# Whole-plane operations in a recurrence, x statistics between two products, and row sums of squares on ScalarE

## The edit

The operations of VectorE on four chunks become operations on whole planes (four chunks in one instruction), except the scans. GpSimd's chunk of each rotation goes to VectorE. ScalarE makes each pair of `turns` and `gain` as soon as its two tanhs are there; the square root, the absolute value and the cosine are one instruction each, the sine two. The transposes of tile t + 2 are made after the fourteenth piece of the projection of tile t + 1 and go into banks 4 to 7. The statistics of x stand between the sine and the cosine product. The columns' mean is taken out of `wout` and `b_out` once, at the start, on VectorE, so that y has mean zero; ScalarE sums the squares of y, GpSimd makes the scale of it, and one operation of VectorE scales and adds the residual. Bank and chunk numbers that follow from that are left out of the diff.

```diff
-        POOL_CHUNKS, DVE_CHUNKS = (0,), (1, 2, 3)
...
-        ORDER = (1, 5, 2, 6, 3, 7, 0, 4)
+
+
+        ORDER = tuple(range(HC))
...
+        TRANSPOSES_AFTER = 13
+        SPLIT_AT = 4
+        PARTS = (slice(0, 2), slice(2, 4))
...
-            def cross_products(t):
-
-                for c in POOL_CHUNKS:
-                    pool.wait_ge(gsin_done, KC * t + c + 1)
-
-                    wait(pool, h_done, 2 * KC * t)
-                    pool.tensor_tensor(cross[:, :, c], xh[:, :, c], both(turns, c), ALU.mult).then_inc(
-                        cross_pool_done, 1)
-
-            def back_cross_products(t):
-
-                for c in POOL_CHUNKS:
-                    pool.wait_ge(scan_done, 2 * (KC * t + c + 1))
-                    pool.tensor_tensor(cross[:, :, c], h[:, :, c], both(sin, c), ALU.mult).then_inc(
-                        back_pool_done, 1)
+                wait(pool, x1_ready, G * t)
+                after_wait(pool)
+                pool.tensor_scalar(y_sc[:, 0], y_ss[:], 1.0 / D, EPS, ALU.mult, ALU.add).then_inc(y_small, 1)
+                pool.wait_ge(y_small, t + 1)
+                pool.tensor_tensor(y_sc[:, 0], y_sc[:, 0], neg_half[:], ALU.pow).then_inc(y_scaled, 1)
             scale_x(0)
...
             def step(t):
-                cross_products(t)
-                if last(t):
-                    back_cross_products(t)
+                if not (isinstance(t, int) and t >= NT - 2):
+                    scale_x(t + 2)
                 if not first(t):
                     scale_y(t - 1)
-                if not (isinstance(t, int) and t >= NT - 2):
-                    scale_x(t + 2)
-                if not last(t):
-                    back_cross_products(t)
...
-            def transposes(t, js):
-                for j in js:
+            def transposes(t):
+                for j in range(G):
                     pe.wait_ge(xn_done, G * t + j + 1)
-                    evacuated(t - 1, len(RINGED) - 4 + j)
+                    if not (isinstance(t, int) and t < 3):
+                        pe.wait_ge(x1_ready, G * (t - 3) + j + 1)
                     for c in range(KC):
-                        mm = pe.transpose(psum[:, j, c * P:(c + 1) * P], xn[:, j, c * P:(c + 1) * P], ident[:])
+                        mm = pe.transpose(psum[:, OUT0 + j, c * P:(c + 1) * P], xn[:, j, c * P:(c + 1) * P],
+                                          ident[:])
                     mm.then_inc(transposed, 1)
...
                             pe.wait_ge(xt_lo_done, G * (t + 1))
+                        evacuated(t - 1, len(RINGED) - 4 + r)
...
+                    if r == TRANSPOSES_AFTER and not last(t):
+                        transposes(t + 1)
...
                 for j in js:
+                    if not (isinstance(t, int) and t > LAST - 2):
+
+                        pe.wait_ge(xt_lo_done, G * (t + 2) + j + 1)
...
-                        pe.wait_ge(h_done, 2 * KC * (t + 1))
+                        pe.wait_ge(h_done, 2 * t + 1)
...
+                        if j == 0 and k == KC:
+                            pe.wait_ge(h_done, 2 * t + 2)
...
             def step(t):
-                if not last(t):
-                    transposes(t + 1, (0, 1, 2))
                 if not first(t):
-                    out_project(t - 1, (0,))
-                if not last(t):
-                    transposes(t + 1, (3,))
-                if not first(t):
-                    out_project(t - 1, (1, 2, 3))
+                    out_project(t - 1)
                 if not last(t):
                     project_and_gates(t + 1)
...
-            def exps(t):
-                act.wait_ge(tanh_done, 2 * HC * (t + 1))
-                for c in range(KC):
-
-                    wait(act, fwd_mul_done, KC * t)
-                    act.activation(turns[:, c], tanh_a[:, c], ACT.Identity, bias=half_turn[:, c:c + 1],
-                                   scale=half_turn[:, c:c + 1]).then_inc(inc_done, 1)
-                for c in range(KC):
-
-                    wait(act, gcos_done, KC * t)
-                    act.activation(gain[:, c], tanh_a[:, c], ACT.Exp, bias=mag2_k[:, c:c + 1],
-                                   scale=mag2_k[:, c:c + 1]).then_inc(mag2_done, 1)
+                    if n % 2 == 1:
+                        exps(t, n // 2)
+                    if r == TRANSPOSES_AFTER and not last(t):
+                        xt_high(t + 1, range(G))
+
+            def exps(t, c):
+                act.wait_ge(tanh_done, 2 * HC * t + 4 * (c + 1))
+
+                wait(act, cross_done, t)
+                act.activation(turns[:, c], tanh_a[:, c], ACT.Identity, bias=half_turn[:, c:c + 1],
+                               scale=half_turn[:, c:c + 1]).then_inc(inc_done, 1)
+
+                wait(act, gcos_done, t)
+                act.activation(gain[:, c], tanh_a[:, c], ACT.Exp, bias=mag2_k[:, c:c + 1],
+                               scale=mag2_k[:, c:c + 1]).then_inc(mag2_done, 1)
             def mags(t):
                 for c in range(KC):
-                    wait(act, scan_done, 2 * (KC * (t - 1) + c + 1))
+                    wait(act, scan_done, 2 * KC * t)
                     act.activation(mag[:, c], tanh_a[:, c], ACT.Exp, bias=mag_k[:, c:c + 1],
                                    scale=mag_k[:, c:c + 1]).then_inc(mag_done, 1)
             def norm_roots(t):
-                for c in range(KC):
-
-                    act.wait_ge(z_done, KC * t + c + 1)
-                    act.activation(gain[:, c], gain[:, c], ACT.Sqrt, scale=-0.25).then_inc(norm_done, 1)
+
+                act.wait_ge(z_done, t + 1)
+                act.activation(gain[:], gain[:], ACT.Sqrt, scale=-0.25).then_inc(norm_done, 1)
             def sines(t):
-                for c in range(KC):
-                    act.wait_ge(frac_done, KC * t + c + 1)
-
-                    wait(act, back_mul_done, KC * t)
-                    act.activation(sin[:, c], frac[:, c], ACT.Sin, scale=-TWO_PI_SAFE).then_inc(sin_done, 1)
-                for c in range(KC):
-                    act.activation(cos[:, c], frac[:, c], ACT.Abs).then_inc(abs_done, 1)
-                for c in range(KC):
-                    act.wait_ge(abs_done, KC * t + c + 1)
-                    act.activation(cos[:, c], cos[:, c], ACT.Sin, bias=halfpi[:, 0:1],
-                                   scale=-TWO_PI_SAFE).then_inc(cos_done, 1)
-
-            def y_normalise(t):
-                for j in range(G):
-                    act.wait_ge(y_scaled, t + 1)
-                    act.activation(psum[:, OUT0 + j, :], psum[:, OUT0 + j, :], ACT.Identity,
-                                   bias=y_sc[:, 1, j:j + 1], scale=y_sc[:, 0, j:j + 1]).then_inc(y_normed, 1)
+                wait(act, back_mul_done, t)
+                for at, part in enumerate(PARTS):
+                    act.wait_ge(frac_done, len(PARTS) * t + at + 1)
+                    act.activation(sin[:, part], frac[:, part], ACT.Sin, scale=-TWO_PI_SAFE).then_inc(sin_done, 1)
+                act.activation(cos[:], frac[:], ACT.Abs).then_inc(abs_done, 1)
+                act.wait_ge(abs_done, t + 1)
+                act.activation(cos[:], cos[:], ACT.Sin, bias=halfpi[:, 0:1],
+                               scale=-TWO_PI_SAFE).then_inc(cos_done, 1)
+
+            def y_squares(t, js=range(G)):
+                for j in js:
+                    act.wait_ge(out_done, G * t + j + 1)
+                    if j == 0:
+
+                        wait(act, y_scaled, t)
+                        act.wait_ge(gain_done, min(t + 2, NT) if isinstance(t, int) else t + 2)
+                    act.activation(tanh_x[:, j], out_bank(t, j), ACT.Square,
+                                   accum_out=y_ss[:, j:j + 1]).then_inc(y_stats, 1)
...
             def step(t):
-                if not last(t):
-                    xt_high(t + 1, (0, 1, 2))
-                exps(t)
-                if not last(t):
-                    xt_high(t + 1, (3,))
+                mags(t)
                 norm_roots(t)
                 sines(t)
-                mags(t)
+                if not first(t):
+                    y_squares(t - 1, range(3))
                 if not last(t):
-                    evacuate(t + 1, slice(0, 1))
+                    evacuate(t + 1, slice(0, SPLIT_AT))
                 if not first(t):
-                    y_normalise(t - 1)
-                if not last(t):
-                    evacuate(t + 1, slice(1, 6))
+                    y_squares(t - 1, (3,))
                 if not (isinstance(t, int) and t >= NT - 2):
                     normalise(t + 2)
                 if not last(t):
-                    evacuate(t + 1, slice(6, None))
+                    evacuate(t + 1, slice(SPLIT_AT, None))
...
+            y_squares(LAST, (0, 1))
...
+            y_squares(LAST, (2, 3))
...
+            dve.wait_ge(wout_loaded, 16)
+            for k in range(HC):
+                dve.bn_stats(wout_bn[:, k], wout[:, k]).then_inc(wout_bn_done, 1)
```

(224 more changed lines are left out.)

50 lines of the change are left out of this document (9 added, 41 removed).

## The program it belongs to

```python
xn = layernorm(x)
xh = xn @ w_in + b_in                                  # 512 -> 1024: real and imaginary half
gate_x = sigmoid(block_diagonal(xh, w_gx, b_gx))       # 8 blocks of 128 -> 64
gate_a = sigmoid(block_diagonal(xh, w_ga, b_ga))
log_a = -8.0 * gate_a * softplus(a_real_param)
a = exp(complex(log_a, a_imag_param * gate_a))
xc = complex(xh[..., :512], xh[..., 512:]) * gate_x
xc = xc * sqrt(maximum(1 - exp(2 * log_a), 1e-6))
h[t] = a[t] * h[t - 1] + xc[t]                          # along the sequence, an associative scan
y = concatenate(h.real, h.imag) @ w_out + b_out         # 1024 -> 512
x1 = x + layernorm(y)
```

## The kernel as it stood

| what | value |
|---|---|
| time, median of 3 runs (lowest to highest) | 2993.7 us (2992.82 to 2995.11) |
| the profiled execution: its own time, its span | 2994.44 us, 2992.5 us |
| TensorE (PE) busy over the span | 2794.9 us (93%) |
| VectorE (DVE) busy | 1594.2 us (53%) |
| ScalarE (ACT) busy | 1232.0 us (41%) |
| GpSimd (POOL) busy | 306.1 us (10%) |

### Profiler output for the unedited kernel

How to read it: one execution, slowest core, us unless ns; L and a number is a source line. 1 busy time by engine, 2 the same in 40 slices (tenths; PEclk the granted TensorE clock), 3 DMA queues, 4 the chain that set the end, 5 groups by cost and what they waited for, 6 DMA issues and landing times.

```text
span 2992.5 us, 32067 instructions
## 1 busy us (share of the span) xinstructions
PE 2794.9 (93%) x11136; PEld 2071.5 (69%) x11136; DVE 1594.2 (53%) x2365; ACT 1232.0 (41%) x1858; POOL 306.1 (10%) x553
## 2 busy tenths in 40 slices
PE   5899889888989985999999999999999999999998
PEld 4455555555555543888888887888887888888887
DVE  4999999999999996423123223223123223223122
ACT  6666667676666652333133133133132233133122
POOL 0111111111111111001001001001001011001000
PEclk9999999999999997999999999999999999999999
DMA  3011112111111012310010010010010010010000
GB/s 121 15 42 43 44 54 70 43 42 43 42 42 42 28 57 80 104 47 12 28 47 15 25 49 10 29 46 11 29 46 12 29 46 11 29 46 11 28 15 15
DMA packets 57897, 115.79 MB, mean 39 GB/s; under 512 B 3946, under 2 KB 4080, under 8 KB 57492
## 3 DMA queue, kind: packets, MB, share of 16 engines
q1 hardware_dynamic: 57748, 113.96, 11.0%
HBM read 80.40 MB, written 33.55 MB: 38 GB/s over the span
## 4 chain that ended last, share of the span: by engine, by line
PE 59%; issue 0%; POOL 0%; ACT 0%; DVE 0%; POOLq 0%; DVEq 0%; ACTq 0%
PE psum L1151 12%; PE psum L1152 11%; PE psum L1153 11%; PE psum L1203 8%; PE psum L1205 8%; PE psum L1204 8%; PE psum L1145 1%; PE psum L1202 1%; POOL y_sc L1098 0%; POOL y_sc L1100 0%; DVE y_bn L1391 0%; DVE hid_lo L1374 0%; ACT psum L1313 0%; ACT psum L1274 0%; ACT hid_hi L1291 0%
## 5 line engine op out<-in xcount | busy, mean ns | idle before, releaser
L1374 DVE TENSOR_TENSOR hid_lo<-psum,hid_hi 128x512 fp32r<-128x512 f32 x256 | 177.1, 692 | 569.4 <-ACT hid_hi L1291 569.4
L470 PE MATMUL psum<-wout,h 128*128 128x512 f32 x1024 | 476.4, 620 | 0.0
L1367 DVE SCALAR_TENSOR_TENSOR psum<-psum,b_s,xn 128x512 f32<-128x512 f32 x128 | 97.1, 759 | 684.2 <-PE psum L1153 684.2
L1151 PE MATMUL psum<-xt_hi,sw_hi 128*128 128x512 f32 x1024 | 398.3, 389 | 0.0
L1152 PE MATMUL psum<-xt_lo,sw_hi 128*128 128x512 f32 x1024 | 398.3, 389 | 0.0
L1153 PE MATMUL psum<-xt_hi,sw_lo 128*128 128x512 f32 x1024 | 398.3, 389 | 0.0
L470 PEld LDWEIGHTS psum<-wout,h 128*128 128x128 f32 x1024 | 206.1, 201 | 242.3 <-issue 239.0
L1291 ACT ACTIVATE hid_hi<-psum 128x512 fp32r<-128x512 f32 x256 | 153.4, 599 | 372.0 <-DVE psum L1367 361.2
L453 PE MATMUL psum<-xt_hi,w_hi 128*128 128x512 f32 x512 | 233.0, 455 | 49.9 <-ACT xh L550 32.4
L1265 ACT ACTIVATE xn<-psum,b_s 128x512 f32<-128x512 f32 x128 | 88.3, 690 | 414.1 <-PE psum L1153 413.9
L1153 PEld LDWEIGHTS psum<-xt_hi,sw_lo 128*128 128x128 f32 x1024 | 192.2, 188 | 40.2
(11 more groups left out here) (147 smaller groups left out, 4791.1 us busy)
## 6 DMA issues: line engine op xcount, KB each, us to landing
rows<-in_x SPq DMA_DIRECT2D x32, 1024.0 KB, 5.4
stage<-in_w SPq DMA_DIRECT2D x72, 256.0 KB, 3.1
x_rows<-rows SPq DMA_DIRECT2D x16, 1024.0 KB, 4.3
rows<-x_rows SPq DMA_DIRECT2D x16, 1024.0 KB, 5.6
out_rows<-rows SPq DMA_DIRECT2D x16, 1024.0 KB, 4.2
stage<-in_sw SPq DMA_DIRECT2D x24, 256.0 KB, 3.5
h<-in_w_in SPq DMA_DIRECT2D x1, 2048.0 KB, 10.1
wout<-in_w_out SPq DMA_DIRECT2D x1, 2048.0 KB, 12.1
```

Of the source, the lines that this page charges most:

```text
L470: mm = pe.matmul(bank, h[:, k // KC, k % KC, j * P:(j + 1) * P], wout[:, k], start=False, stop=(k == HC - 1))
L1151: pe.matmul(bank, w_hi[:, kc, at], xt_hi[:, kc], start=(kc == 0), stop=False)
L1374: dve.tensor_tensor(hid_lo[:, k % 2], bank, hid_hi[:, k % 2].bitcast(F32), ALU.subtract).then_inc(hid_lo_done, 1)
```

## Forecast, written ahead of the run

VectorE was taken to bound the first block, with TensorE a near second limit; 3.5 us a tile over some 14 tiles, 49 us, less about 5 for centring `wout`, gave 44 us: 2950 us, 2912 to 2985 in 8 cases of 10.

## Measured

Change in run time: -3.2%.

The changed kernel takes 2899.0 us (median of 4 runs, 2895.7 to 2902.4) against 2994.4 us; the ratio is 0.968, 95% interval 0.9665 to 0.9699.

A forecast was written before the change was run, and what follows sets the result against it.

The forecast's parts named there:

- VectorE sets the pace: First block: VectorE is busy for 336.7 of 350 us, TensorE for 313.1, ScalarE for 228.6, so VectorE limits it.
- GpSimd's products, running beside VectorE's operations, cost VectorE 2.1 us a tile: First rotation: GpSimd's neighbouring work slows VectorE by 1.1 us in `turns` and 1.0 in `cross` a tile; this goes.
- Statistics of y on VectorE, 3.1 us a tile: Per tile VectorE loses the statistics of y, 2.6 us, and their aggregates, about 0.5.
- Chunks to planes, 3 us less 1.5 for the latencies between dependent planes: VectorE per tile: 39 instructions fewer save about 3 us; nine exposed latencies between dependent planes cost an estimated 1.5.
- Waits of VectorE that go (1.9 us a tile) and come (2 to 3, for the square root and the sine as whole planes): Idle 1.4 us before `xt_lo` and 0.5 before `turns` goes; waiting for whole-plane square root and sine adds 2 to 3.
- TensorE caps the gain at about 6 us a tile: TensorE, busy 62.6 us of 70 a tile, becomes a near second limit, capping the gain at about 6.
- Taking the mean out of `wout` at the start costs 5 us: At the kernel's start, centring `wout` takes about 5 us off the gain.
- 3.5 us a tile over 14 tiles: Net gain taken for the tiles: 3.5 us each over some 14 tiles, 49 us.
- 4.5 us less work: VectorE's work per tile falls by about 4.5 us, GpSimd's two added chunks and exposed latencies included.

## Review

### Why the prediction was wrong

The change made the kernel faster by 95 us, 2994.4 to 2899.0, not by the 44 forecast. The main cause of the gain is that VectorE, which set the pace of the first block with 66.8 us of work in 69.6 us a tile, has 6.9 us less to do. Some 76 of the 95 us are that, and 18.5 are the new order of the work. Three kernels between the two divide the gain. Giving GpSimd's two products to VectorE in the old kernel made it 30.5 us faster, 2963.4. The changed kernel with nearly the same work of VectorE as that one (its planes cut into four chunks again, and four statistics a tile put back) takes 2944.9, 18.5 less. Without the four statistics it takes 2910.4, 34.5 less, and with planes for chunks it is the changed kernel, 11.4 less. The shares of the last two depend on the order in which they are taken: with planes the statistics cost 16.6 us, not 34.5. Of the new order one part was tried alone: with the statistics of x back in their old place, behind the rotation, the changed kernel takes 10.6 us more. What the other parts of the order give was not tried one by one.

Point by point:

- **VectorE sets the pace: right before, and no longer after.** The changed kernel with GpSimd's products put back has 2.1 us a tile less for VectorE and takes the same 2899.0 us. More work on VectorE still costs time there, but only in part: 3.0 us a tile of statistics cost 1.1.
- **GpSimd's products, running beside VectorE's operations, cost VectorE 2.1 us a tile: this step failed.** The prediction found the stall beside the first rotation (1.1 us in `turns` and 1.0 in `cross`, in fact one stall of 2.1) and put the like one beside the second rotation at nothing. That one is in the scans of h, where one scan of eight takes 3.34 us instead of 1.26. It stood among the groups by line as a mean of 1511 ns, for a scan that otherwise takes 1.26 us. That is 2.1 us a tile, some 31 us in 15 tiles, of the 51 us by which the forecast was short. With GpSimd's products gone and nothing else changed, the old kernel took 30.5 us less; the first stall alone would only have paid for the two chunks, which cost VectorE 2.1 to 2.3 us.
- **Statistics of y on VectorE, 3.1 us a tile: right** (3.0 in the timeline). **Chunks to planes, 3 us less 1.5 for the latencies between dependent planes: right** in the net (1.8 by the differences between starts); the 1.5 was read from no row.
- **Waits of VectorE that go (1.9 us a tile) and come (2 to 3, for the square root and the sine as whole planes): right in the net, wrong in the parts.** VectorE waited 2.2 us a tile and waits 2.6. The old wait before `xt_lo` (the part of the transposes that VectorE moves out of PSUM) was not shown to be one for the transposes: it has no releaser in the profile. In its place `xt_lo` now waits for `xt_hi`, ScalarE's part (1.1 us a tile). Of the new waits the one for the sine came to 1.0 us a tile, none is for the square root, and 0.4 are for the scale of y.
- **TensorE caps the gain at about 6 us a tile: right in size, in part by luck.** The steady tiles gained 6.6. TensorE's busy time alone would have allowed more: it was 62.3 us of 69.6 and fell to 60.0, and TensorE still waits 3.0 us a tile. It waits for `xt_lo`, whose `xt_hi` stands behind an unbroken run of ScalarE: moves out of PSUM, tanhs and exponentials. In the timeline TensorE ends the transposes at 617.05 us, ScalarE gets to `xt_hi` at 620.29, and TensorE goes on at 621.74. That this loop sets the new pace is read from the timeline; no kernel with an earlier `xt_hi` was run.
- **Taking the mean out of `wout` at the start costs 5 us: wrong.** The first scan of the angles starts at 60.4 us, 60.0 before.
- **3.5 us a tile over 14 tiles: too little.** With 4.5 us less work and the waits 0.4 more, the prediction's own terms give 4.1, and 15 tiles count.

The 51 us of the miss add up from these: 31 for the second stall, some 12 for 4.1 us in 15 tiles instead of 3.5 in 14, 5 for `wout`, and 3 that were gained behind the last scan of the angles.

### What to carry to other kernels

When a helper engine takes a share of the work of the engine that sets the pace, price what it does to its neighbour: look for one operation out of a group of equals that is longer by the helper's own length, and read a group's mean against the same operation elsewhere. A share of work given to GpSimd can pay only if it runs beside operations that it doesn't hold up; in these runs these were operations with one input in SBUF. After a gain, look which wait has grown: here further savings on VectorE (2.1 us a tile) brought nothing, and TensorE's wait for `xt_hi` and `xt_lo` stayed at 3.0 us a tile.

### What the runs showed of the hardware

GpSimd is held up by VectorE as well. In the changed kernel GpSimd's small operations (4 values a partition, 0.20 us before) last as long as VectorE's product beside them. The timelines of VectorE and GpSimd:

```profile
580.83 4.42 DVE L782 TENSOR_TENSOR cross<-xh,turns 128x4096 f32<-128x4096 f32 x1
...
581.04 4.26 POOL L354 TENSOR_SCALAR x_sc<-x_mv 128x4 f32<-128x4 f32 x1
```

The scale of x so takes GpSimd 13 us instead of 1.8, and POOL's busy time grew from 306.1 to 364.8 us although its products are gone. With VectorE's planes cut into chunks, GpSimd is busy for 53.0 us between 300 and 900 us, with planes for 145.0. For the scale of x no wait of another engine is listed. The scale of y, beside the scans of h, is a different matter: the operation with `neg_half` took 1.01 us before and mostly takes 1.90 now, and in four tiles of ten VectorE's residual waits for it, 0.9 us. GpSimd's timeline and VectorE's:

```profile
538.74 1.90 POOL L374 TENSOR_TENSOR y_sc<-y_sc,neg_half 128x4 f32<-128x4 f32 x1
...
540.78 2.73 DVE L821 SCALAR_TENSOR_TENSOR rows<-psum,y_sc,rows 128x512 f32<-128x512 f32 x4 [0.94 <-POOL y_sc L374]
```

An instruction more is cheap: after `frac<-gain,cos` as one plane the next operation starts 2.17 us after its start, after four chunks 2.41, so an instruction has some 0.08 us of its own. The Trainium skill, "Perfetto Trace Analysis", section "Optimizing Scalar/DVE Operations", gives about 60 ns of overhead for an instruction of VectorE on SBUF; the trace shows a little more.

TensorE's granted clock (1.00 is 2.4 GHz, 0.50 is 1.2 GHz) was 0.95 on average between 300 and 900 us before and 0.99 after, while its waits fell from 7.4 to 3.0 us a tile. With chunks and statistics, at 4.9 us a tile of waits, it was 0.97.

Left open is a wait of VectorE of 2.8 to 3.6 us without a releaser at the start of every second tile, where its loop over two tiles begins. Both kernels of the old order have it, none of the new order does, even with chunks and statistics back. So the count of VectorE's instructions alone doesn't make it; what does was not tried.
